# A relative-position bias built by one matmul over overlapping pieces of its table, and fillers placed around it

## The chip, the cores and the metric

One core of a Trainium2 chip runs the whole kernel. The metric is the device time of one execution in microseconds (us), lower is better. The profile is of one execution; its times are counted from the first instruction of the program.

## The reference

The input is 32 images of 16x16 pixels with 96 channels. Each image is normalised in 32 groups of three channels, then cut into windows of 16 tokens, and each window goes through attention with three heads of 32 channels and a bias that depends on the relative position of two tokens in a 4x4 grid. The result is added to the input.

```python
def attention(x, Wqkv, bqkv, Wm, bm, rel_table):      # x: (32, 16, 16, 96)
    qkv = x @ Wqkv + bqkv                              # 96 -> 288
    q, k, v = split(qkv)                               # three heads of 32
    attn = einsum('bgihd,bgjhd->bghij', q * SCALE, k)
    bias = rel_table[REL_IDX].reshape(16, 16, 3).transpose(2, 0, 1)
    attn = softmax(attn + bias)
    out = einsum('bghij,bgjhd->bgihd', attn, v)
    return out @ Wm + bm

out = x + attention(group_norm(x), ...)
```

`rel_table` has 49 rows (7x7 relative positions) of three heads. Row `REL_IDX[i, j]` is `(yi - yj + 3) * 7 + (xi - xj + 3)` for query token i at (yi, xi) and key token j at (yj, xj).

## The kernel before

The kernel treats the input as 16 tiles of 512 tokens (two images each) and runs 20 steps over them. It is a software pipeline written out by hand: each engine has its own program, a loop over the steps in which functions work on tiles of different age (`st.has(-1)` is the tile of the step before), and engines wait for each other on counted semaphores. Nothing is reordered: what stands first in an engine's program goes first, and a wait holds everything behind it on that engine.

The stages of a tile are these. SyncE loads it. TensorE transposes it (`transpose_x`) so that channels lie on partitions. VectorE takes the mean and the variance of each channel (`channel_stats`), TensorE averages them within groups (`group_stats_product`), VectorE adds the pieces up (`group_means`). The factor 1/sqrt(variance) is a power on GpSimd (`rstd`), and `shift` is minus the mean times that factor. ScalarE normalises the tile (L458). TensorE then makes q and the first head of k (`q_product`), v and the third head (`v_product`) and the second head (`k_second_head`). Scores, softmax, the product with v and the output product follow over the next steps. In step 0 the first tile's small steps (`first_rstd`) run on VectorE, except the power, which stays on GpSimd (L388).

The bias enters the scores as extra rows of the contraction: partitions 96 to 127 of `k_bd` hold, for a pair of two windows, the bias of each of 32 queries against 32 keys of each head, with -1e30 where the windows differ, and the same rows of `q_t` hold an identity. This table is made once, in the opening:

- GpSimd makes a one-hot array `rel_hot` of 49 table rows by 16 keys by 16 queries with four selections (L334); ScalarE copies it for the second window (L416).
- TensorE multiplies it with the table, one matmul of three columns (heads) for each key (`bias`, L714), after the first group product.
- In step 1, ahead of the second tile's statistics, VectorE copies the result to `k_bd` for both windows (`copy_bias`, L520).
- GpSimd masks it with two selections (`mask_bias`, L343 and L346), after the first tile's power.
- VectorE spreads it to all 16 pairs of both buffers (`spread_bias`, L531).

`keep_warm(n)` is n matmuls of a zero tile, whose result nobody reads, to give TensorE work. The order on TensorE in step 0 is: four fillers, the first tile's transposes, three fillers, its group product, the bias, the second tile's transposes, two fillers. Step 1 begins with the q product.

In step 1 GpSimd also fills `o_t` (L391) and `v_bd` (L393), behind its small steps for the second tile's normalisation (L374 to L385).

Of the kernel before, what the change touches and what calls it, by code (L numbers as in the profile page):

```python
# [30 lines left out]
ALU = mybir.AluOpType  # L31
# [3 lines left out]
P = 128  # L35
# [7 lines left out]
def build_preact_window_attention(nc, x, w_qkv, b_qkv, w_m, b_m, rel_table, out):  # L43
# [4 lines left out]
    WIN = 16  # L48
    GRID = 4
    REL = 2 * GRID - 1  # L50
    SCALE = float(D) ** -0.5
    IMG = HH * WW
    TOK = 512
# [12 lines left out]
    with ExitStack() as ctx:  # L66
# [12 lines left out]
        group_avg = sb("group_avg", [C, C])  # L79
        w_qkv_sb = sb("w_qkv_sb", [P, 3 * C])  # L80
        w_m_sb = sb("w_m_sb", [P, C])
        rel_sb = sb("rel_sb", [N_REL, H])
        rel_hot = sb("rel_hot", [N_REL, WIN, PAIR])
        zero_t = sb("zero_t", [P, 1])
        mhalf_t = sb("mhalf_t", [C, IMGS])

# [35 lines left out]
        o_tail = [bank[0:C, 0:NB // 2 * PPB * (D + 1)].rearrange("c (b j e) -> c b j e", b=NB // 2, e=D + 1)  # L122
                  for bank in (ps_q, ps_v[:, :, :].rearrange("p b t -> p (b t)"))]
        ps_k1 = ps_ok[C:P, NB // 2:NB, :].rearrange("d b t -> d (b t)")
        ps_bias = ps_s[C:P, 0:H * WIN].rearrange("q (h k) -> q h k", h=H)
        ps_g = ps_y[0:C, NB * C:NB * C + 4 * IMGS]
        g_ps = ps_g.rearrange("p (e a i) -> p a i e", e=2, a=2)
        v_ps = ps_v[:, :, D:].rearrange("p b (h d) -> p b h d", h=H)
# [14 lines left out]
        pool_zeroed = sem("pool_zeroed")  # L143
        dve_consts = sem("dve_consts")
        act_zeroed = sem("act_zeroed")
        hot_ready = sem("hot_ready")
        eye_ready = sem("eye_ready")
        bias_done = sem("bias_done")
        bias_copied = sem("bias_copied")
# [110 lines left out]
        @block.sync  # L260
        def _(sp):
            def load(st, d):
                slot = (st.s + d) % X_SLOTS
                if st.after(d - X_SLOTS):
                    sp.wait_ge(x_kept, st.n(d - X_SLOTS))
                sp.dma_start(x_in[:, slot, :].rearrange("p (b c) -> p b c", b=NB), x_dram[st.chunk(d)]).then_inc(x_loaded[slot], 16)

            def store(st, d):
                slot = (st.s + d) % Y_SLOTS
                if st.added_in_place(d):  # L270
                    sp.wait_ge(y_tail, 2)
                else:
                    sp.wait_ge(y_ready, st.n(d))
                sp.dma_start(out_dram[st.chunk(d)], y_out[:, slot, :].rearrange("p (b c) -> p b c", b=NB)).then_inc(y_stored[slot], 16)

            def spread_v(st, d):
                par = (st.s + d) % 2
                sp.wait_ge(v_copied, st.n(d))
                if st.after(d - 2):
                    sp.wait_ge(pv_done, st.n(d - 2))  # L280
                for j in range(PPB):
                    rows = slice(j * PAIR, (j + 1) * PAIR)
                    sp.dma_start(v_bd[rows, par, j, :, :, :].rearrange("k b h e -> k (b h e)"),
                                 v_sb[rows, par, :, :, :].rearrange("k b h e -> k (b h e)")).then_inc(v_spread[par], 16)

            first = x_in[:, 0, :].rearrange("p (b c) -> p b c", b=NB)
            sp.dma_start(first[:, 0:NB // 2, :], x_dram[0][:, 0:NB // 2, :]).then_inc(x_head_loaded, 16)
            sp.dma_start(first[:, NB // 2:NB, :], x_dram[0][:, NB // 2:NB, :]).then_inc(x_loaded[0], 16)
            sp.dma_start(w_qkv_sb[0:C, :], w_qkv).then_inc(weights_loaded, 16)
            sp.dma_start(rel_sb[:, :], rel_table).then_inc(rel_loaded, 16)  # L290
            load(Step(1), 0)
            sp.wait_ge(dve_consts, 4)
            sp.dma_start(w_qkv_sb[C:C + 1, :], b_qkv.rearrange("(a n) -> a n", a=1)).then_inc(weights_loaded, 16)
            sp.dma_start(w_m_sb[0:C, :], w_m).then_inc(weights_loaded, 16)
            sp.dma_start(w_m_sb[C:C + 1, :], b_m.rearrange("(a n) -> a n", a=1)).then_inc(weights_loaded, 16)
            for c in range(2, X_SLOTS):
                load(Step(c), 0)
            sp.wait_ge(act_zeroed, 3)
            sp.wait_ge(dve_consts, 6)
            for s in range(2, STEPS):  # L300
                st = Step(s)
                if X_SLOTS <= s + 1 < CHUNKS:
                    load(st, 1)
                if st.at(3):
                    sp.wait_ge(pool_zeroed, 2)
                if st.has(-2) and not st.x_stays(-2):
                    spread_v(st, -2)
                if st.has(-X_SLOTS):
                    store(st, -X_SLOTS)
            for slot in range(Y_SLOTS):  # L310
                sp.wait_ge(y_stored[slot], 16 * (CHUNKS // Y_SLOTS))

        @block.gpsimd
        def _(pool):

            nc.gpsimd.memset(ident[:, :], 0.0).then_inc(pool_filled, 1)
            nc.gpsimd.memset(group_avg[:, :], 0.5 / GROUP_CH).then_inc(pool_filled, 1)
            nc.gpsimd.memset(rel_hot[:, :, :], 0.0).then_inc(pool_filled, 1)
            nc.gpsimd.memset(mhalf_t[:, :], -0.5).then_inc(pool_filled, 1)
            pool.wait_ge(pool_filled, 4)  # L320
            nc.gpsimd.affine_select(out=ident[:, :], in_=ident[:, :], compare_op=ALU.not_equal, fill=1.0,
                                    base=0, pattern=[[-1, P]], channel_multiplier=1).then_inc(pool_consts, 1)
            avg = group_avg[:, :].rearrange("c (g e) -> c g e", e=GROUP_CH)
            nc.gpsimd.affine_select(out=avg, in_=avg, compare_op=ALU.is_ge, fill=0.0, base=0,
                                    pattern=[[-GROUP_CH, C // GROUP_CH], [0, GROUP_CH]],
# [2 lines left out]
            nc.gpsimd.affine_select(out=avg, in_=avg, compare_op=ALU.is_ge, fill=0.0, base=GROUP_CH - 1,  # L328
                                    pattern=[[GROUP_CH, C // GROUP_CH], [0, GROUP_CH]],
                                    channel_multiplier=-1).then_inc(pool_consts, 1)  # L330

            for ky in range(GRID):
                hot = rel_hot[:, ky * GRID:(ky + 1) * GRID, 0:WIN].rearrange("r k (y x) -> r k y x", x=GRID)
                nc.gpsimd.affine_select(out=hot, in_=hot, compare_op=ALU.not_equal, fill=1.0,  # L334
                                        base=-((GRID - 1 - ky) * REL + GRID - 1),
                                        pattern=[[1, GRID], [-REL, GRID], [-1, GRID]],
                                        channel_multiplier=1).then_inc(pool_consts, 1)

            def mask_bias():

# [24 lines left out]
            def step(st):  # L365
                add_residual(st)
                if st.has(0) and not st.at(0):
# [16 lines left out]
                    pool.wait_ge(rstd_steps, st.n_rstd(0, 4))  # L384
                    nc.gpsimd.tensor_tensor(shift[:, par, :], neg_mean, rstd[:, par, :], ALU.mult).then_inc(norm_ready, 1)  # L385
                if st.at(0):
                    pool.wait_ge(first_rstd_steps, 3)
                    nc.gpsimd.tensor_tensor(rstd[:, 0, :], var_eps[:, :], mhalf_t[:, :], ALU.pow).then_inc(first_rstd_steps, 1)  # L388
                    mask_bias()
                if st.at(1):  # L390
                    nc.gpsimd.memset(o_t[C:P, :, :], 1.0).then_inc(pool_zeroed, 1)  # L391
                    pool.wait_ge(pool_zeroed, 1)
# [17 lines left out]
        def _(act):  # L410
            act.wait_ge(dve_consts, 2)
            for par in range(2):
                nc.scalar.copy(k_bd[0:C, par, :, :, :].rearrange("c n h k -> c (n h k)"),
                               zero_t[0:C, :].broadcast_to([C, PAIRS * H * PAIR])).then_inc(act_zeroed, 1)
            act.wait_ge(pool_consts, 2 + GRID)
            nc.scalar.copy(rel_hot[:, :, WIN:PAIR], rel_hot[:, :, 0:WIN]).then_inc(hot_ready, 1)  # L416
            nc.scalar.copy(v_bd[:, 0, :, :, :, :].rearrange("p j b h e -> p (j b h e)"),
                           zero_t[:, :].broadcast_to([P, PPB * NB * H * (D + 1)])).then_inc(act_zeroed, 1)

# [81 lines left out]
        def _(dve):  # L501
# [13 lines left out]
            def copy_bias():  # L515

                dve.wait_ge(bias_done, 1)
                first = k_bd[C:P, 1, 0, :, :].rearrange("q h (w k) -> q h w k", w=2)
                for w in range(2):
                    last = nc.vector.tensor_copy(first[:, :, w, :], ps_bias)  # L520
                last.then_inc(bias_copied, 1)

            def spread_bias(par):

# [34 lines left out]
            def channel_stats(st):  # L559
                if st.has(0):  # L560
# [4 lines left out]
                        dve.wait_ge(xt_head, 1)  # L565
                    else:
                        dve.wait_ge(xt_done, st.n(0))
                    for i in range(IMGS):
                        if st.at(0) and i == 1:
                            dve.wait_ge(xt_done, 1)  # L570
                        last = nc.vector.bn_stats(chan_parts[:, i, :], st.x_bank(0, i)[0:C, i * IMG:(i + 1) * IMG])  # L571
# [49 lines left out]
            def first_rstd():  # L621
# [6 lines left out]
                dve.wait_ge(first_rstd_steps, 2)  # L628
                nc.vector.tensor_scalar(var_eps[:, :], var[:, :], 0.0, EPS, ALU.max, ALU.add).then_inc(first_rstd_steps, 1)

                dve.wait_ge(first_rstd_steps, 4)
                nc.vector.tensor_tensor(shift[:, 0, :], neg_mean, rstd[:, 0, :], ALU.mult).then_inc(norm_ready, 1)  # L632

# [29 lines left out]
            def step(st):  # L663
                k_last_head(st)
                if st.at(CHUNKS):
                    spread_v_low(st)
                if st.at(1):
                    copy_bias()
                channel_stats(st)
                if not st.drains():  # L670
                    scores_less_max(st)
                    reciprocals(st)
# [29 lines left out]
        def _(pe):  # L702
# [6 lines left out]
            def bias():  # L709

                pe.wait_ge(rel_loaded, 16)
                pe.wait_ge(hot_ready, 1)
                for key in range(WIN):
                    last = nc.tensor.matmul(ps_bias[:, :, key], rel_hot[:, key, :], rel_sb[:, :], start=True, stop=True,  # L714
                                            tile_position=(0, C))
                last.then_inc(bias_done, 1)

            def transpose_x(st):
                if st.has(0):
# [101 lines left out]
            def group_stats_product(st):  # L821
                if st.has(0):

                    if st.at(0):
                        pe.wait_ge(pool_consts, 2)
                    pe.wait_ge(stats_ready, st.n(0))
                    if st.after(-1):
                        pe.wait_ge(group_copied, st.n(-1))
# [39 lines left out]
            def step(st):  # L868
                if st.at(0):
                    transpose_x(st)  # L870
                    keep_warm(3)
                    group_stats_product(st)
                    bias()
                    transpose_x(Step(1))
                    keep_warm(2)
                elif st.at(1):
# [43 lines left out]
```

## Time and profile before

| what | value |
|---|---|
| time, median of two runs | 108.05 us (106.64 and 109.45) |
| profiled execution, its own time | 108.03 us |
| its span, first to last instruction | 106.3 us |
| mean granted TensorE clock | 0.984 |
| busy share of the span: TensorE | 92% |
| VectorE | 86% |
| ScalarE | 77% |
| GpSimd | 50% |

The span leaves out what lies before the first and after the last instruction. A busy share is an average over the opening, the steady steps and the end; the change is in the opening alone, which ends with the q product of step 1, some 10 us into the span.

### The profile page before, as it was taken

Reading aid. Unit: us, or ns where it says so; the run is one execution under the profiler, and the core shown is the slowest. Engines: PE = TensorE matmul, PEld = TensorE weight load, DVE = VectorE, ACT = ScalarE, POOL = GpSimd, SP = SyncE. Lnnn points to the kernel's source line nnn. Section 1 sums busy time; section 2 is a strip of 40 time slices with the busy share of each in tenths; the row PEclk is TensorE's granted clock in tenths of the full one; section 3 lists DMA queues with packets and bytes.
Section 4 is the critical chain, followed back from the end, with each engine's and each line's share of the span. In section 5 each row is a group of like instructions: output and inputs, shape, how many; then the busy total and the mean of one; then the engine's idle time right before and its main releaser. Section 6 shows DMA issues by size and latency. Waiting matters only on the chain.

```text
span 106.3 us, 3921 instructions
## 1 busy us (share of the span) xinstructions
PE 97.4 (92%) x1436; PEld 79.3 (75%) x1436; DVE 91.1 (86%) x265; ACT 81.8 (77%) x169; POOL 53.4 (50%) x124
## 2 busy tenths in 40 slices
PE   5999988799999999999999999999999999998850
PEld 5786645678787887888888787878888887777650
DVE  5757389899999999899999899999999999989950
ACT  6983569688897979697969787979797979999210
POOL 6921767353637373646465555646463646400330
PEclk9995899999999999999999999999999999999999
DMA  1750001242252554444442654442635322320025
GB/s 47 158 148 0 0 6 38 65 125 75 67 145 54 134 121 117 102 109 114 115 115 52 159 132 96 107 126 52 159 83 149 88 72 61 89 80 0 3 74 148
DMA packets 19903, 9.53 MB, mean 90 GB/s; under 512 B 17995, under 2 KB 19884, under 8 KB 19884
## 3 DMA queue, kind: packets, MB, share of 16 engines
q1 hardware_dynamic: 19884, 9.29, 35.0%
q8 instruction: 11, 0.18, 0.7%
q14 instruction: 8, 0.07, 0.2%
HBM read 3.30 MB, written 3.15 MB: 61 GB/s over the span
## 4 chain that ended last, share of the span: by engine, by line
PE 72%; DVE 10%; ACT 7%; issue 5%; POOLq 1%; POOL 1%; DVEq 0%; ACTq 0%
PE ps_y L763 12%; PE ps_q L852 11%; PE ps_v L864 11%; PE ps_s L783 11%; PE ps_ok L817 9%; PE ps_ok L795 6%; PE ps_x L734 5%; PE ps_q L707 3%; PE ps_q L849 2%; ACT v_bd L473 2%; DVE shifted L602 2%; DVE chan_parts L571 1%; DVE row_max L595 1%; DVE o_t L660 1%; PE ps_y L832 1%
## 5 line engine op out<-in xcount | busy, mean ns | idle before, releaser
L363 POOL TENSOR_TENSOR y_out<-y_sb,y_out 128x384 f32<-128x384 f32 x14 | 14.0, 1003 | 25.1 <-ACT y_sb L435 19.0
L864 PEld LDWEIGHTS ps_v<-w_qkv_sb,xn_t 128*128 128x128 f32 x128 | 17.3, 198 | 7.2 <-issue 7.2
L864 PE MATMUL ps_v<-w_qkv_sb,xn_t 128*128 128x128 f32 x128 | 17.6, 282 | 0.0
L484 ACT ACTIVATE expd<-shifted 128x384 f32<-128x384 f32 (+1 forms) x17 | 8.5, 503 | 11.0 <-DVE shifted L602 10.9
L852 PE MATMUL ps_q<-xn_t,w_qkv_sb 128*128 128x512 f32 x30 | 16.9, 644 | 0.0
L795 PE MATMUL ps_ok<-xn_t,w_qkv_sb 128*32 128x512 f32 x32 | 16.7, 604 | 0.0
L817 PE MATMUL ps_ok<-v_bd,exp_t 128*32 128x132 f32 x360 | 16.6, 277 | 0.0
L763 PE MATMUL ps_y<-w_m_sb,o_t 128*128 128x96 f32 x120 | 16.2, 278 | 0.2 <-DVE o_t L660 0.2
L458 ACT ACTIVATE xn_t<-ps_x,shift,rstd 96x256 f32<-96x256 f32 x31 | 15.7, 555 | 0.8 <-DVE shift L632 0.4
L783 PE MATMUL ps_s<-k_bd,q_t 128*32 128x96 f32 x496 | 13.6, 248 | 2.9 <-ACT k_bd L445 1.6
L763 PEld LDWEIGHTS ps_y<-w_m_sb,o_t 128*128 128x128 f32 x120 | 14.5, 191 | 1.2 <-DVE o_t L660 0.6
L783 PEld LDWEIGHTS ps_s<-k_bd,q_t 128*32 128x32 f32 x496 | 10.5, 109 | 5.2 <-issue 5.0
L817 PEld LDWEIGHTS ps_ok<-v_bd,exp_t 128*32 128x32 f32 x360 | 12.7, 108 | 0.4 <-DMA v_bd<-v_sb 0.3
L571 DVE BATCH_NORM_STATS2 chan_parts<-ps_x 96x6 f32<-96x256 f32 x31 | 11.8, 419 | 1.2 <-PE ps_x L734 0.6
L383 POOL TENSOR_TENSOR rstd<-var_eps,mhalf_t 96x2 f32<-96x2 f32 x15 | 10.7, 714 | 2.3 <-POOL var_eps L379 2.1
L495 ACT COPY k_bd<-ps_q 32x512 f32<-32x512 f32 x16 | 9.3, 580 | 2.2 <-PE ps_q L849 1.8
L445 ACT COPY k_bd<-k_t 32x128 f32<-32x128 f32 x32 | 9.4, 293 | 2.0 <-DVE k_t L545 1.4
L660 DVE STREAM_TRANSPOSE o_t<-o_n 96x512 f32<-96x512 f32 (+1 forms) x17 | 10.8, 638 | 0.0
L639 DVE TENSOR_TENSOR o_n<-ps_ok,o_rcp 96x512 f32<-96x512 f32 x15 | 10.3, 686 | 0.4 <-DVE o_rcp L611 0.2
L547 DVE STREAM_TRANSPOSE k_bd<-ps_v 32x128 f32<-32x128 f32 x32 | 9.9, 309 | 0.7
L602 DVE TENSOR_TENSOR shifted<-ps_s,row_max 128x384 f32<-128x384 f32 (+1 forms) x16 | 8.7, 545 | 1.5
L496 ACT ACTIVATE q_t<-ps_q 96x512 f32<-96x512 f32 x16 | 9.5, 593 | 0.2
(91 smaller groups left out, 160.3 us busy)
## 6 DMA issues: line engine op xcount, KB each, us to landing
out_dram<-y_out SPq DMA_DIRECT2D x16, 192.0 KB, 2.3
x_in<-in_x_dram SPq DMA_DIRECT2D x15, 192.0 KB, 2.9
v_bd<-v_sb SPq DMA_DIRECT2D x56, 49.5 KB, 2.0
x_in<-in_x_dram SPq DMA_DIRECT2D x2, 96.0 KB, 2.2
w_qkv_sb<-in_L_conv_Wqkv_dram SPq DMA_DIRECT2D x1, 108.0 KB
w_m_sb<-in_L_conv_Wm_dram SPq DMA_DIRECT2D x1, 36.0 KB
rel_sb<-in_L_conv_rel_table_dram SPq DMA_DIRECT2D x1, 0.6 KB
w_qkv_sb<-in_L_conv_bqkv_dram SPq DMA_DIRECT2D x1, 1.1 KB
```

What stands on the lines that cost most here:

```text
L363: nc.gpsimd.tensor_tensor(y_out[:, slot, :], y_sb[:, st.s % 2, :], residual_x, ALU.add).then_inc(y_ready, 1)
L383: nc.gpsimd.tensor_tensor(rstd[:, par, :], var_eps[:, :], mhalf_t[:, :], ALU.pow).then_inc(rstd_steps, 1)
L458: last = nc.scalar.activation(dst, src, ACT.Identity, bias=shift[:, par, i:i + 1], scale=rstd[:, par, i:i + 1])
L571: last = nc.vector.bn_stats(chan_parts[:, i, :], st.x_bank(0, i)[0:C, i * IMG:(i + 1) * IMG])
L602: nc.vector.tensor_tensor(shifted[:, rows, :], s_ps[part][:, rows, :], row_max[:, rows].unsqueeze(2).broadcast_to([P, (b1 - b0) * H, PAIR] ...
L660: nc.vector.transpose(o_t[0:C, par, b0 * P:b1 * P], o_n[:, b0:b1, :, :].rearrange("c b j d -> c (b j d)")).then_inc(o_ready, 1)
L763: last = nc.tensor.matmul(y_ps[:, b * C:(b + 1) * C], o[:, b, :], w_m_sb[:, :], start=True, stop=True)
L783: last = nc.tensor.matmul(pair_s.rearrange("q h k -> q (h k)"), q_t[:, par, n, :], k_bd[:, par, n, :, :].rearrange("r h k -> r (h k)"), st ...
L795: nc.tensor.matmul(ps_k1, w_qkv_sb[:, C + D:C + 2 * D], xn_t[:, par, :], start=True, stop=True, tile_position=(0, C)).then_inc(k1_done, 1)
L817: last = nc.tensor.matmul(st.o_ps(-3, part, b0, b1)[h * D:(h + 1) * D, b - b0, :, :], exp_t[:, par, b, h, :], v_bd[:, par, :, b, h, :], st ...
L852: nc.tensor.matmul(ps_q[:, :], w_qkv_sb[:, 0:C + D], xn_t[:, par, :], start=True, stop=True).then_inc(q_done, 1)
L864: last = nc.tensor.matmul(ps_v[:, b, :], xn_t[:, par, b * P:(b + 1) * P], w_qkv_sb[:, 2 * C - D:3 * C], start=True, stop=True)
```

## The change

The table is loaded as 25 overlapping pieces: piece r holds, for each of four grid rows, the 12 numbers (four positions by three heads) that begin at table row r + 7y. For a key at (ky, kx) the piece that begins at table row (3 - ky) * 7 + (3 - kx) holds the bias of all 16 queries. So the one-hot array is only 25 pieces by 32 keys (both windows), `key_hot`, made by one selection, and one matmul gives all keys by heads, windows and queries. Its result has keys on partitions; a VectorE transpose of 32x32 blocks turns it into the form of `k_bd` while it copies.

Around it the order changes. TensorE runs two fillers, the bias and one filler ahead of the first group product, in place of three fillers ahead and the bias behind it. VectorE turns the bias in step 0, ahead of the first group means; it takes the statistics of the second tile's first image ahead of the first `shift`. GpSimd masks ahead of the first power. ScalarE no longer copies the one-hot array.

```diff
+    BASES = (GRID - 1) * (REL + 1) + 1
...
-        rel_sb = sb("rel_sb", [N_REL, H])
-        rel_hot = sb("rel_hot", [N_REL, WIN, PAIR])
+        rel_win = sb("rel_win", [BASES, GRID, GRID * H])
+        key_hot = sb("key_hot", [BASES, 2, GRID, GRID])
...
-        ps_bias = ps_s[C:P, 0:H * WIN].rearrange("q (h k) -> q h k", h=H)
+        ps_bias = ps_s[C:P, 0:H * PAIR]
...
-            sp.dma_start(rel_sb[:, :], rel_table).then_inc(rel_loaded, 16)
+            rel_from_base = bass.AP(rel_table.tensor, 0, [[H, BASES], [REL * H, GRID], [1, GRID * H]])
+            sp.dma_start(rel_win[:, :, :], rel_from_base).then_inc(rel_loaded, 16)
...
-            nc.gpsimd.memset(rel_hot[:, :, :], 0.0).then_inc(pool_filled, 1)
+            nc.gpsimd.memset(key_hot[:, :, :, :], 0.0).then_inc(pool_filled, 1)
...
+            nc.gpsimd.affine_select(out=key_hot[:, :, :, :], in_=key_hot[:, :, :, :], compare_op=ALU.not_equal, fill=1.0,
+                                    base=-(BASES - 1), pattern=[[0, 2], [REL, GRID], [1, GRID]],
+                                    channel_multiplier=1).then_inc(pool_consts, 1)
...
-            for ky in range(GRID):
-                hot = rel_hot[:, ky * GRID:(ky + 1) * GRID, 0:WIN].rearrange("r k (y x) -> r k y x", x=GRID)
-                nc.gpsimd.affine_select(out=hot, in_=hot, compare_op=ALU.not_equal, fill=1.0,
-                                        base=-((GRID - 1 - ky) * REL + GRID - 1),
-                                        pattern=[[1, GRID], [-REL, GRID], [-1, GRID]],
-                                        channel_multiplier=1).then_inc(pool_consts, 1)
...
                 if st.at(0):
+                    mask_bias()
                     pool.wait_ge(first_rstd_steps, 3)
                     nc.gpsimd.tensor_tensor(rstd[:, 0, :], var_eps[:, :], mhalf_t[:, :], ALU.pow).then_inc(first_rstd_steps, 1)
-                    mask_bias()
...
-            act.wait_ge(pool_consts, 2 + GRID)
-            nc.scalar.copy(rel_hot[:, :, WIN:PAIR], rel_hot[:, :, 0:WIN]).then_inc(hot_ready, 1)
...
                 dve.wait_ge(bias_done, 1)
-                first = k_bd[C:P, 1, 0, :, :].rearrange("q h (w k) -> q h w k", w=2)
-                for w in range(2):
-                    last = nc.vector.tensor_copy(first[:, :, w, :], ps_bias)
-                last.then_inc(bias_copied, 1)
+                nc.vector.transpose(k_bd[C:P, 1, 0, :, :].rearrange("q h k -> q (h k)"), ps_bias).then_inc(bias_copied, 1)
...
-                    for i in range(IMGS):
+                    for i in range(1 if st.at(1) else 0, IMGS):
...
+                dve.wait_ge(xt_done, 2)
+                nc.vector.bn_stats(chan_parts[:, 0, :], x_banks[1][0:C, 0:IMG])
                 dve.wait_ge(first_rstd_steps, 4)
                 nc.vector.tensor_tensor(shift[:, 0, :], neg_mean, rstd[:, 0, :], ALU.mult).then_inc(norm_ready, 1)
...
-                if st.at(1):
+                channel_stats(st)
+                if st.at(0):
                     copy_bias()
-                channel_stats(st)
...
-                pe.wait_ge(hot_ready, 1)
-                for key in range(WIN):
-                    last = nc.tensor.matmul(ps_bias[:, :, key], rel_hot[:, key, :], rel_sb[:, :], start=True, stop=True,
-                                            tile_position=(0, C))
-                last.then_inc(bias_done, 1)
+                pe.wait_ge(pool_consts, 2)
+                rel_q = rel_win[:, :, :].rearrange("r y (x h) -> r h (y x)", h=H)
+                nc.tensor.matmul(ps_bias.rearrange("k (h w q) -> k h w q", h=H, w=2),
+                                 key_hot[:, :, :, :].rearrange("r w y x -> r (w y x)"),
+                                 rel_q.unsqueeze(2).broadcast_to([BASES, H, 2, WIN]), start=True, stop=True,
+                                 tile_position=(0, C)).then_inc(bias_done, 1)
...
                 if st.at(0):
                     transpose_x(st)
-                    keep_warm(3)
+                    keep_warm(2)
+                    bias()
+                    keep_warm(1)
                     group_stats_product(st)
-                    bias()
                     transpose_x(Step(1))
                     keep_warm(2)
```

## Rows read from the trace of the kernel before

**Rows 1.** The first line of the profile's page.

```profile
span 106.3 us, 3921 instructions
```

**Rows 2.** Chain of waits in the opening: start us, us, what ended last.

```profile
4.30 0.95 PE ps_q L707 x6
...
8.11 1.99 PE ps_q L849 x4
...
10.32 1.71 PE ps_v L864 x8
```

**Rows 3.** Busy time by stretch: us, PE, PEld, DVE, ACT, POOL, PEclk, DMA share, GB/s.

```profile
1.13:4.76 3.63, 3.63 (x16) 3.12 (x17) 2.94 (x7) 3.62 (x3) 3.33 (x8) 1.00 0.61 133
4.76:8.17 3.41, 2.96 (x51) 2.56 (x50) 1.95 (x13) 2.76 (x5) 1.36 (x4) 1.00 0.53 133
8.17:11.56 3.39, 3.39 (x16) 2.54 (x17) 1.83 (x7) 1.42 (x3) 0.91 (x5) 0.50 0.00 0
```

**Rows 4.** The fillers' weight loads from 4.6 to 4.9 us: ns min/median/max.

```profile
L707 PEld LDWEIGHTS ps_q<-warm_t x4: 192/256/333, 4.3 to 4.9; 128*128 128x128 f32 x4
```

**Rows 5.** Timeline of TensorE: start us, us, line, operation, shape, count.

```profile
5.71 1.14 PE L714 MATMUL ps_s<-rel_sb,rel_hot 49*32 49x3 f32 x32
6.79 0.64 PE L734 MATMUL ps_x<-ident,x_in 128*96 128x128 f32 x4
7.27 0.61 PE L707 MATMUL ps_q<-warm_t 128*128 128x128 f32 x4
...
15.69 1.13 PE L852 MATMUL ps_q<-xn_t,w_qkv_sb 128*128 128x512 f32 x2
16.66 1.05 PE L864 MATMUL ps_v<-w_qkv_sb,xn_t 128*128 128x128 f32 x8
```

**Rows 6.** Timeline of VectorE, idle time before in brackets.

```profile
5.05 0.16 DVE L577 SCALAR_TENSOR_TENSOR chan_stats<-chan_parts,chan_sq 96x4 f32<-96x4 f32 x1
5.64 0.16 DVE L619 TENSOR_REDUCE group_stats<-ps_y 96x4 f32<-96x8 f32 x1 [0.44 <-PE ps_y L832]
...
6.22 0.17 DVE L629 TENSOR_SCALAR var_eps<-var 96x2 f32<-96x2 f32 x1
...
8.95 0.96 DVE L531 COPY k_bd<-k_bd 32x1536 f32<-32x1536 f32 x1
10.38 0.16 DVE L619 TENSOR_REDUCE group_stats<-ps_y 96x4 f32<-96x8 f32 x1 [0.47 <-PE ps_y L832]
...
13.62 0.76 DVE L571 BATCH_NORM_STATS2 chan_parts<-ps_x 96x6 f32<-96x256 f32 x2 [0.56 <-PE ps_x L734]
...
14.49 0.68 DVE L575 TENSOR_SCALAR chan_stats<-chan_parts 96x4 f32<-96x4 f32 x1
```

**Rows 7.** Timeline of GpSimd, idle time before in brackets.

```profile
6.48 0.70 POOL L388 TENSOR_TENSOR rstd<-var_eps,mhalf_t 96x2 f32<-96x2 f32 x1 [1.34 <-DVE var_eps L629]
7.89 0.31 POOL L343 TENSOR_SCALAR_AFFINE_SELECT k_bd<-k_bd 32x96 f32<-32x96 f32 x1 [0.71 <-DVE k_bd L520]
8.35 0.30 POOL L346 TENSOR_SCALAR_AFFINE_SELECT k_bd<-k_bd 32x96 f32<-32x96 f32 x1
...
13.72 1.42 POOL L393 MEMSET v_bd<- 128x1584 f32 x1
```

**Rows 8.** Timeline of SyncE's queue: the issue of the table's load.

```profile
2.32 0.37 SPq L290 DMA_DIRECT2D rel_sb<-in_L_conv_rel_table_dram  x1
```

**Rows 9.** The profile's DMA parts: packets, MB, share; KB each, us to landing.

```profile
q1 hardware_dynamic: 19884, 9.29, 35.0%
...
x_in<-in_x_dram SPq DMA_DIRECT2D x15, 192.0 KB, 2.9
...
x_in<-in_x_dram SPq DMA_DIRECT2D x2, 96.0 KB, 2.2
```

**Rows 10.** All instructions of lines 783 and 547: ns min/median/max.

```profile
L783 PE MATMUL ps_s<-k_bd,q_t x496: 242/246/270, 14.0 to 96.5; 128*32 128x96 f32 x166
...
L547 DVE STREAM_TRANSPOSE k_bd<-ps_v x32: 307/309/311, 12.4 to 95.5; 32x128 f32<-32x128 f32 x32
```

More of the change, by code:

```diff
@@ L145, in build_preact_window_attention @@
         act_zeroed = sem("act_zeroed")
-        hot_ready = sem("hot_ready")
         eye_ready = sem("eye_ready")
@@ L824, in group_stats_product @@
                     if st.at(0):
-                        pe.wait_ge(pool_consts, 2)
+                        pe.wait_ge(pool_consts, 3)
                     pe.wait_ge(stats_ready, st.n(0))
```

## The prediction

> **What bounds the kernel now.** I read the chain of waits first, for the opening only, because the change touches nothing that runs after 10 us. It goes through TensorE's fillers, the first group product, VectorE's small steps, GpSimd's power, and from 8.11 us it is TensorE itself: the first q product takes 1.99 us and v takes 1.71 [rows 2]. So a shorter bias product is worth nothing by itself: it lies in 5.71 to 6.85 [rows 5], while the chain is with VectorE and GpSimd [rows 6, 7]. What the change can win or lose is (a) time in the chain ahead of q, and (b) TensorE's speed from q on.
>
> For (b) I cut the opening into stretches by granted clock. It is 0.50 (1.2 GHz) from 8.17 to 11.56 us, and TensorE is busy all 3.39 us of it [rows 3]. The column reads 1.00 from the start, but the fillers' weight loads between 4.6 and 4.9 us go from 333 ns to 192 [rows 4], so I read the opening as low too, until about 4.7. Before that rise TensorE had run 3.63 us without a break, in fillers and transposes of 128 columns. Before the fall at 8.17 it was busy 2.96 of 3.41 us [rows 3], but 1.14 us of this were 32 bias matmuls of three columns each, with transposes (0.64) and two fillers (0.61) behind [rows 5]. The engine was not idle there; it had little to stream.
>
> The price of the low stretch, from rows at either level: the same 1,024 columns of q take 1.99 us in it and 1.13 later, v takes 1.78 against 1.05 (the chain's share of v is 1.71) [rows 2, 5]. By the q ratio 3.39 us would shrink by 1.46, by halving by 1.70.
>
> The profiled execution took 108.03 us with a span of 106.3 [rows 1], so 1.7 us lie around the span; it is within 0.02 of the median, 108.05, of two runs that lie 2.8 us apart. I add to and subtract from 108.03.
>
> **The change part by part.** *GpSimd and ScalarE in the opening.* Four selections, a large fill and one ScalarE copy go, one selection on 25x32 comes. None of these engines is what the chain waits for before 6.48, and the group average that the first product needs still comes from selections that now start earlier. Zero; what hides it is the fillers, up to 5.25. The table's load stays one issue in the same place of SyncE's queue (0.37 us, [rows 8]); even if its 100 pieces cost 0.1 us more to issue, the loads behind it have slack.
>
> *Bias product ahead of the group product.* A matmul written once shows as two records (three fillers are x6 in [rows 2]). The six filler passes end at 5.25; with 192 ns each for two fewer, the bias starts near 4.9. It has 96 columns on 32: the nearest row is the scores' matmul of that shape, 246 ns [rows 10]. Overlapped, two passes add 0.25; one behind the other, 0.49; nothing if they fit in the gap ahead of the group product, whose statistics end at 5.21 [rows 6]. I take 0.12, as that gap and the last filler overlap part of it: the group means go from 5.64 to about 5.76.
>
> *The wait for the table ahead of it.* Before, the wait came after the group product. Now filler, group product and the next transposes queue behind it. The landing isn't in the trace; issued at 2.32 [rows 8], it lands at 4.5 if it takes the 2.2 us of a half tile, at 5.2 with the 2.9 us of a whole one [rows 9]. It's a small transfer, so I take 4.5: no stall. The upper end is 0.3.
>
> *The copy becomes a transpose, and sits before the group means.* VectorE's transposes of 32x128 take 309 ns [rows 10], so 96 columns should take 0.23 to 0.31. It waits for the bias (about 5.3) and ends near 5.6, before the group product comes back at 5.76. VectorE was idle for 0.44 us there [rows 6]: hidden. Without that cover it costs its 0.25.
>
> *The masks go ahead of the power on GpSimd.* The two masks took from 7.89 to 8.65, 0.76 us [rows 7]. Behind them now wait the power and so the shift, both normalisations and q. Started at about 5.75 they end at 6.5; before, the power began at 6.48 [rows 7], released by the end of the third small step that starts at 6.22 [rows 6], and that step now ends 0.12 later. So the masks cost 0 to 0.2 beyond the 0.12. I take 0.15 in all for the whole part ahead of q: it starts at 8.26.
>
> *One image's statistics ahead of the shift.* 0.38 us (half of 0.76, [rows 6]) in VectorE's idle wait for the power, which takes 0.70 [rows 7]. It needs the second tile's transposes, which now follow the group product at once: 5.8 to 6.4 if that tile, a whole one issued behind the table, has landed after 2.9 us, near 5.6. Hidden up to a landing near 6.2. Behind the shift there is then 0.38 less, and the two copies of the bias are gone too, so the spreading of the bias (0.96 us, [rows 6]) ends near 9.35 instead of 9.91. That matters only if q gets faster.
>
> *The clock.* Fillers are five in both kernels. But in the new order 32 three-column matmuls are replaced by two passes of 96 columns, and everything behind them moves up by about 1 us. TensorE then has nothing from about 7.0 (5.7, when the group product ends, plus 0.64 and 0.61 less their overlap) until q at 8.26. Whether the clock falls is the question on which the sum depends, and no row decides it. For "no fall": what preceded the fall was a sparse stretch, and the new one is denser between 4.9 and 7. The lowest run of before, 106.64, is 1.4 below the profiled execution, about what the stretch costs, as if some executions lack it. For "fall": the idle 1.2 us ahead of q.
>
> What follows without it: q and the group product shed 0.93 to 1.07 of the stretch's 2.15 us (8.17 to 10.32), v the rest. TensorE's whole saving, 1.46 to 1.70, doesn't arrive. VectorE's negation in the third tile's statistics took 0.68 us, from 14.49 to 15.17, and the GpSimd fill of v_bd runs from 13.72 to 15.14 [rows 6, 7]: it stands until the fill ends. That fill comes behind GpSimd's steps on the second tile's group means (10.38, [rows 6]), which move only with q. The group means then come at 9.5 to 9.6, past the spreading at 9.35, and the fill ends 0.8 to 0.9 earlier, the 0.15 included. The statistics would otherwise be 1.3 to 1.55 earlier, and would reach that step at about 13.0, when the fill has just begun. So 0.85 of the gain is kept if the fill holds it, 1.55 if the negation gets in first. Late next is ScalarE's sequence from the exponentials on, as before. I take 0.9: 108.03 - 0.9 = 107.1, with ends of 106.5 and 107.3.
>
> **The rivals.** *1. The low stretch stays.* The same work is slow; only the 0.15 in the head of the chain is left: 108.2. For it: the new idle time ahead of q, and an unchanged number of fillers. Against it: TensorE was hardly idle before the old fall. [...] The old trace, with 2.96 of 3.41 us busy ahead of the fall, doesn't show idleness as the only cause.
>
> *2. Slower: the bias path becomes the head of the chain.* Table, bias product, transpose and masks now run in series ahead of the power. It decides from a landing later than 4.9: at 5.2 it adds 0.3 to the 0.15. With the low stretch unchanged that's 108.5, and 108.7 if the two passes run one behind the other. For it: the landing isn't shown. Against it: 2.2 us for a transfer 20 times larger than the 100 pieces of 48 bytes. The Trainium skill, "DMA: Bandwidth & Descriptors", section "Why a DMA increments its semaphore by 16 and not by 1", says that a load runs on the largest number of engines up to 16 that divides the outer sizes: 5 for 25 rows, 7 for the old 49. An estimate by that rule: 20 pieces on an engine in place of 7, at the mean of 30 ns a packet (35.0% of 16 engines' span over 19,884 packets, [rows 9]), is 0.4 us later, a landing of 4.9 to 5.6, and this rival's time up to 108.9. No row before shows it.
>
> *3. The change doesn't do what it says: the low stretch moves.* If the fall comes later, it covers v, the second head of k and the scores: 3.39 us at half speed again, part of it hidden behind ScalarE, 108.0 to 108.7.
>
> **How the numbers follow.** Forecast (no low stretch) 0.50; rival 1 0.32; rival 2 0.10; rival 3 0.08. Predicted: 107.1, the likeliest case's own range being 106.5 to 107.3. The range of 8 in 10 takes in rivals 1 and 2 up to 108.7, and 0.2 below 106.5 for the spread of the runs: 106.3 to 108.7. Two per cent, about what a measurement of this kernel can tell from no change, is 2.16 us: below 105.9 or above 110.2. None of the cases reaches either by its own terms, but the runs lie 2.8 us apart; from the forecast's lower end I give 0.13 to faster, from rivals 2 and 3 0.06 to slower, 0.81 to within.
>
> **What would show it.** No stretch at 0.50 behind 8 us, with q in about 1.15 us: the clock step is right. A bias matmul that starts near 4.9 without a DMA as releaser: the landing is right. The power between 6.55 and 6.7: the masks' price. The negation standing until the fill's end, near 14.3: why only 0.9 is kept. I'm wrong if q still takes 2 us, if TensorE stands at the bias, or if the opening's start stays at the low level for longer.

## The result and the profile after

The new kernel took 109.68 us (median of 11 executions, 108.61 to 110.35), the kernel before 108.06 (10 executions, 106.64 to 109.71). I forecast 107.1 and a range up to 108.7. The ratio, 1.0219 (interval 1.0166 to 1.0271), leaves out executions over 1.5% above the fastest timed one of their kernel, which are five of the 10 of before and one of the 11 of the new kernel, so it sets nearly all of the new kernel against the short half of before. Over all executions the new kernel is slower by 1.5% by the medians and by 1.3% by the means (109.41 and 108.03). Below I read medians, highest and lowest times, and how many executions lie under 107.5.

The profiled execution of the new kernel is the odd one: it took 107.05 us, less than any of the 11 timed ones. Its rows show what the forecast described, and so don't show why the kernel is slower. First the page's line, the chain of waits (start, length, what), and the busy time by stretch (columns as in [rows 3]).

```profile
span 105.3 us, 3853 instructions
```

```profile
4.34 0.59 PE ps_q L701 x4
4.93 0.36 PE ps_s L708 x2
5.30 0.42 PE ps_q L701 x2
...
8.51 1.10 PE ps_q L844 x4
...
9.78 1.09 PE ps_v L859 x8
```

```profile
4.53:7.00 2.47, 2.38 (x22) 1.70 (x20) 1.87 (x10) 1.83 (x2) 0.76 (x3) 1.00 0.82 209
7.00:8.51 1.51, 0.00 (x1) 0.03 (x1) 0.90 (x6) 0.71 (x2) 0.58 (x1) 1.00 0.01 1
8.51:11.85 3.34, 3.34 (x21) 1.94 (x22) 2.02 (x5) 2.06 (x5) 1.33 (x4) 1.00 0.00 0
```

q takes 1.10 us and v 1.09, against 1.99 and 1.71 in [rows 2]; no stretch at 0.50 follows 8 us as in [rows 3]. But from 7.00 to 8.51 TensorE does nothing, and this execution shows no fall of the clock after it. Next the timelines of TensorE, VectorE and GpSimd, which answer to [rows 5], [rows 6] and [rows 7], and the table's issue, which answers to [rows 8].

```profile
4.87 0.43 PE L708 MATMUL ps_s<-rel_win,key_hot 25*32 25x96 f32 x2
...
5.64 0.24 PE L827 MATMUL ps_y<-chan_stats,group_avg 96*32 96x8 f32 x6
5.82 0.65 PE L729 MATMUL ps_x<-ident,x_in 128*96 128x128 f32 x4
6.30 0.61 PE L701 MATMUL ps_q<-warm_t 128*128 128x128 f32 x4
8.51 1.10 PE L844 MATMUL ps_q<-xn_t,w_qkv_sb 128*128 128x256 f32 x4 [1.60 <-ACT xn_t L453]
```

```profile
5.33 0.29 DVE L513 STREAM_TRANSPOSE k_bd<-ps_s 32x96 f32<-32x96 f32 x1
5.94 0.16 DVE L611 TENSOR_REDUCE group_stats<-ps_y 96x4 f32<-96x8 f32 x1 [0.32 <-PE ps_y L827]
...
6.55 0.17 DVE L621 TENSOR_SCALAR var_eps<-var 96x2 f32<-96x2 f32 x1
6.63 0.42 DVE L624 BATCH_NORM_STATS2 chan_parts<-ps_x 96x6 f32<-96x256 f32 x1
...
8.53 0.96 DVE L523 COPY k_bd<-k_bd 32x1536 f32<-32x1536 f32 x1
9.84 0.16 DVE L611 TENSOR_REDUCE group_stats<-ps_y 96x4 f32<-96x8 f32 x1 [0.35 <-PE ps_y L827]
...
13.33 1.23 DVE L567 TENSOR_SCALAR chan_stats<-chan_parts 96x4 f32<-96x4 f32 x1
```

```profile
6.24 0.30 POOL L343 TENSOR_SCALAR_AFFINE_SELECT k_bd<-k_bd 32x96 f32<-32x96 f32 x1
6.87 0.71 POOL L386 TENSOR_TENSOR rstd<-var_eps,mhalf_t 96x2 f32<-96x2 f32 x1 [0.33 <-DVE var_eps L621]
...
13.12 1.42 POOL L390 MEMSET v_bd<- 128x1584 f32 x1
```

```profile
2.33 0.37 SPq L291 DMA_DIRECT2D rel_win<-in_L_conv_rel_table_dram  x1
```

### The profile page after: what moved, and what is told of

It reads as the page before. It is cut to its first block, busy times and chain, and to the rows that moved or that the text cites. A ratio compares the mean times of both kernels' runs of the same rounds, so it can differ in the third digit from the quotient of the medians.

```text
span 105.3 us, 3853 instructions
## 1 busy us (share of the span) xinstructions
PE 95.1 (90%) x1406; PEld 77.2 (73%) x1406; DVE 91.4 (87%) x264; ACT 81.5 (77%) x168; POOL 51.4 (49%) x121
## 4 chain that ended last, share of the span: by engine, by line
PE 64%; DVE 17%; ACT 8%; issue 6%; POOLq 1%; POOL 1%; DVEq 0%; ACTq 0%
PE ps_q L847 10%; PE ps_y L758 10%; PE ps_v L859 9%; PE ps_s L778 9%; PE ps_ok L812 8%; PE ps_ok L790 5%; PE ps_x L729 5%; PE ps_q L701 3%; DVE chan_parts L563 2%; DVE shifted L594 2%; DVE o_t L654 2%; DVE k_bd L539 2%; ACT v_bd L468 2%; DVE row_max L587 2%; DVE chan_stats L567 1%
## 5 line engine op out<-in xcount | busy, mean ns | idle before, releaser
L859 PEld LDWEIGHTS ps_v<-w_qkv_sb,xn_t 128*128 128x128 f32 x128 | 16.7, 191 | 7.2 <-issue 7.2
L859 PE MATMUL ps_v<-w_qkv_sb,xn_t 128*128 128x128 f32 x128 | 17.0, 276 | 0.0
L563 DVE BATCH_NORM_STATS2 chan_parts<-ps_x 96x6 f32<-96x256 f32 x30 | 11.5, 420 | 1.0 <-PE ps_x L729 0.6
```

The lines of the kernel that those rows point to most:

```text
L859: last = nc.tensor.matmul(ps_v[:, b, :], xn_t[:, par, b * P:(b + 1) * P], w_qkv_sb[:, 2 * C - D:3 * C], start=True, stop=True)
```

## The experiments

Theory A: the time is made by where TensorE's low level lies in the opening, and that differs from one execution to the next; the new order leaves q and v at the low level in most of them. Theory B: the chain ahead of q is longer in every execution. Theory C: the table's landing varies and holds TensorE. The last column is the kernel before, run on the same chip in the same session. There are three sessions, each on another chip: b0 to e3, e4 to e7, e8 to e11. The new kernel itself has only the executions of the result.

| run | what it is | median (lowest to highest), us | under 107.5 | before: median, under 107.5 |
|---|---|---|---|---|
| b0 | before, unchanged | 107.17 (106.51 to 110.11) | 7 of 12 | 108.24, 10 of 23 |
| e1 | new form, old order | 106.74 (106.06 to 109.58) | 9 of 12 | as b0 |
| e2 | new, wide fillers | 108.86 (108.29 to 109.53) | 0 of 6 | as b0 |
| e3 | new, masks behind | 109.42 (108.06 to 109.98) | 0 of 6 | as b0 |
| e4 | new, fillers together | 109.63 (107.74 to 109.94) | 0 of 7 | 107.17, 9 of 17 |
| e5 | e1, four fillers behind | 107.30 (106.40 to 108.49) | 8 of 12 | as e4 |
| e6 | before, one filler ahead | 108.45 (106.25 to 109.36) | 1 of 6 | as e4 |
| e7 | new, table first | 109.42 (107.86 to 110.10) | 0 of 6 | as e4 |
| e8 | new, five fillers behind | 107.34 (106.75 to 108.64) | 7 of 12 | 107.45, 16 of 29 |
| e9 | e1, three fillers behind | 106.58 (106.00 to 107.19) | 12 of 12 | as e8 |
| e10 | e1, no filler behind | 109.06 (106.19 to 109.87) | 1 of 6 | as e8 |
| e11 | e8, masks behind | 107.25 (106.84 to 108.76) | 8 of 12 | as e8 |

**b0, before unchanged.** 

> The kernel before, unchanged, to see how its executions differ. Theory A (clock: TensorE's low stretch lies elsewhere in each execution, and this makes the time): the times spread over some 3 us again, from 106.6 to 109.7, and the mean granted clock of the executions goes with their time. Theory B (path: the new kernel is slower because its chain ahead of the q product is longer in every execution): the times of before are one group with noise, unrelated to the clock. Theory C (the table's landing varies): the same, as before waits for the table off the path.

Seven executions lie at 106.51 to 107.21, five at 109.12 to 110.11, none between. So the kernel before is two kernels in time, and 108.06 is a median that few executions take. The mean granted clock went with the time, but not in the direction that a low level would suggest: the five long ones all read 1.0, the short ones 0.992 to 0.998. Why that reading misleads is shown with e3.

**e1, form alone: the old order on all engines, with the new table, product and transpose.** 

> The new form of the bias (25 pieces, one matmul, VectorE transpose) in the old order on every engine: bias behind the group product, copy in step 1, masks behind the power, no early statistics. Theory A: the three-column matmuls are gone but TensorE has 0.8 us less to do ahead of q, so the low stretch stays or moves; median 107.5 to 109, spread of 3 us. Theory B: the chain ahead of q is as before, q starts at 8.1, median 108.0. Theory C: the wait for the table is off the path again, median 108.0.

```diff
-                    keep_warm(2)
-                    bias()
-                    keep_warm(1)
+                    keep_warm(3)
                     group_stats_product(st)
+                    bias()
```

(Copy, masks and the early statistics go back to their old places too.) 106.74 is below all three expectations. Nine of 12 are in the short group, so the loss is in the order, not in the form. In the profiled execution, a short one, TensorE is idle for 1.15 us ahead of q, against 1.60 in that of the new kernel.

```profile
8.53 1.10 PE L842 MATMUL ps_q<-xn_t,w_qkv_sb 128*128 128x256 f32 x4 [1.15 <-ACT xn_t L453]
```

This speaks against B only if the order's path is cheap, which e11 takes up.

**e2, wide fillers.** 

> The new kernel with wider fillers: where it has four, two and two fillers of 128 columns it has two of 512 and one of 128, one of 512, and two of 512, of about the same length in time. Theory A: TensorE reaches and keeps its higher level in all executions; spread under 1 us, median 107.0 to 107.3. Theory B and theory C: as the new kernel, 109.7, with its spread of 1.7 us.

```diff
-                        keep_warm(4)
+                        keep_warm_wide(2)
+                        keep_warm(1)
...
-                    keep_warm(2)
+                    keep_warm_wide(1)
                     bias()
                     keep_warm(1)
                     group_stats_product(st)
                     transpose_x(Step(1))
-                    keep_warm(2)
+                    keep_warm_wide(2)
```

My premise was wrong: the opening's two wide fillers (four records) alone took 3.64 us, where they and a narrow one were to take about as long as the four narrow ones, 2.08 us in the new kernel's profiled execution. So q begins 1.35 us later than in the new kernel (9.86 against 8.51).

```profile
1.13 3.64 PE L705 MATMUL ps_q<-warm_t 128*128 128x512 f32 x4 [1.13 <-DVE zero_t L498]
...
9.86 1.10 PE L850 MATMUL ps_q<-xn_t,w_qkv_sb 128*128 128x256 f32 x4 [0.33 <-ACT xn_t L453]
```

The spread is 1.2 us, where A said under 1, and q is at the high level, but the delay hides what it's worth. Inconclusive.

**e3, masks behind the power.** 

> The new kernel with the two masks behind the first power on GpSimd, as before. Theory B: the power starts up to 0.25 us earlier, median 109.4. Theory A: the 0.25 is all, and the spread of 108.6 to 110.4 stays. Theory C: no change, 109.7.

```diff
                 if st.at(0):
-                    mask_bias()
                     pool.wait_ge(first_rstd_steps, 3)
                     nc.gpsimd.tensor_tensor(rstd[:, 0, :], var_eps[:, :], mhalf_t[:, :], ALU.pow).then_inc(first_rstd_steps, 1)
+                    mask_bias()
```

109.42, none under 107.5. Its profiled execution took 109.98, so it shows what a long one looks like. Timeline of TensorE, then v's weight loads from 11.5 to 12.4 us and, for comparison, from 18 to 20 (ns min/median/max), then the busy time of the stretch with q and v in it:

```profile
7.35 1.06 PE L701 MATMUL ps_q<-warm_t 128*128 128x128 f32 x4
9.06 2.05 PE L844 MATMUL ps_q<-xn_t,w_qkv_sb 128*128 128x256 f32 x4 [0.65 <-ACT xn_t L453]
11.04 0.29 PE L827 MATMUL ps_y<-chan_stats,group_avg 96*32 96x8 f32 x6
11.26 2.08 PE L859 MATMUL ps_v<-w_qkv_sb,xn_t 128*128 128x128 f32 x8
13.27 1.55 PE L790 MATMUL ps_ok<-xn_t,w_qkv_sb 128*32 128x512 f32 x2
```

```profile
L859 PEld LDWEIGHTS ps_v<-w_qkv_sb,xn_t x6: 288/333/338, 11.3 to 12.3; 128*128 128x128 f32 x6
...
L859 PEld LDWEIGHTS ps_v<-w_qkv_sb,xn_t x8: 190/192/192, 18.0 to 19.1; 128*128 128x128 f32 x8
```

```profile
10.90:14.31 3.41, 3.41 (x17) 2.16 (x16) 1.05 (x4) 1.74 (x4) 2.11 (x6) 1.00 0.00 0
```

Everything up to the second head of k runs at the low level: q 2.05 against 1.10 in the profiled execution of the new kernel, v 2.08 against 1.16, k 1.55 against 1.04 (whole lengths on the timeline), 2.4 us in all. The clock column says 1.00 throughout: until its first change it shows nothing, as in the opening of [rows 3, 4]. So a long time beside a mean near 1.0 is read as a TensorE that rose to its high level late. (The 0.992 of this execution comes from a low stretch at its end, where TensorE has no more to do.) b0's five long executions fit that, though none of them has a trace.

**e4, the three fillers in one row, the bias behind them.** 

> The new kernel with its three fillers ahead of the group product in one row and the bias behind them, in place of two, bias, one. Theory A, sharper now (the bias matmul and the wait for q break the row of full matmuls that precedes the rise of TensorE's clock, so in most executions the rise comes only after q and v): more executions near 107 than 1 in 12, about half; median 107.3 to 108.9. Theory B (the longer chain ahead of q in every execution): as the new kernel, 109.5. Theory C (the table's landing): 109.5, perhaps 0.2 less, as the wait comes 0.4 us later.

```diff
-                    keep_warm(2)
+                    keep_warm(3)
                     bias()
-                    keep_warm(1)
                     group_stats_product(st)
```

The sharper form of A missed: 109.63, none under 107.5. The trace shows another way to a low q. The clock was high by the bias at 5.30, which took 0.43 us as in the new kernel's profiled execution, against 0.52 in e3. It fell at 8.59, when TensorE had been idle since 6.91 (1.88 us in all ahead of q), and stayed at 0.50 to 15.42. Timeline, then stretches:

```profile
6.31 0.61 PE L701 MATMUL ps_q<-warm_t 128*128 128x128 f32 x4
8.79 2.05 PE L844 MATMUL ps_q<-xn_t,w_qkv_sb 128*128 128x256 f32 x4 [1.88 <-ACT xn_t L453]
```

```profile
5.18:8.59 3.41, 1.74 (x18) 1.18 (x16) 2.05 (x10) 1.68 (x3) 1.34 (x3) 1.00 0.45 115
8.59:15.42 6.83, 6.62 (x23) 3.89 (x24) 2.25 (x7) 2.75 (x7) 3.50 (x7) 0.50 0.00 0
```

The place of the bias among the fillers made no difference; the idle stretch ahead of q may. e5, e8, e9 and e10 change the fillers in that stretch alone.

**e5, new form, old order, four fillers behind the second tile's transposes.** 

> The new form in the old order, with four fillers in place of two behind the second tile's transposes, in TensorE's idle time ahead of q. Theory A: the executions at 107.8 to 109.6 (3 of 12 without these fillers) become fewer; median 106.7, highest under 108.5. Theory B and theory C: no change from 106.74 with its three outliers; if the fillers still run when q is ready, up to 0.5 more.

```diff
                     transpose_x(Step(1))
-                    keep_warm(2)
+                    keep_warm(4)
```

No execution above 108.49, where e1 had one at 109.58: as A for the long ones. The median, 107.30, is above e1's 106.74, where A expected 106.7.

**e6, the kernel before with one filler ahead of the group product.** 

> The kernel before with one filler in place of three ahead of the group product. TensorE waits there for the statistics anyway, so the chain ahead of q is not longer. Theory A: the rise is missed in most executions, so most times are at 108.6 to 110.3, median 109.5. Theory B: no change, the share of executions near 106.8 stays at about half. Theory C: no change.

```diff
                     transpose_x(st)
-                    keep_warm(3)
+                    keep_warm(1)
                     group_stats_product(st)
```

One of 6 under 107.5 (few executions), where before had 9 of 17: less TensorE work, on a path that isn't longer (the group product begins at 5.36, as before, after 0.62 us of idle time), and a slower kernel. A's direction; its median, 108.45, is a us below the one expected. In its profiled execution (108.49) the clock is low from the start, the bias takes 1.84 us against 1.14 in [rows 5], and q runs partly at the low level without any idle time ahead of it:

```profile
9.22 1.60 PE L849 MATMUL ps_q<-xn_t,w_qkv_sb 128*128 128x256 f32 x4
```

**e7, the table's load ahead of the weights'.** 

> The new kernel with the table's load issued ahead of the weights' load, about 0.5 us earlier. Theory C: the wait goes, median 107.0 to 108.0. Theory A and theory B: no change, median 109.5.

```diff
+            sp.dma_start(rel_win[:, :, :], rel_from_base).then_inc(rel_loaded, 16)
             sp.dma_start(w_qkv_sb[0:C, :], w_qkv).then_inc(weights_loaded, 16)
-            sp.dma_start(rel_win[:, :, :], rel_from_base).then_inc(rel_loaded, 16)
```

109.42: no change. With the timelines of the new kernel and of e3, where the bias follows the fillers at 4.87 and 5.07 without a gap, this ends theory C. The profiled execution, 109.37, has a mean clock of 1.0 and, as in e3, a q at the low level behind a short wait:

```profile
9.43 2.04 PE L844 MATMUL ps_q<-xn_t,w_qkv_sb 128*128 128x256 f32 x4 [0.72 <-ACT xn_t L453]
```

**e8, the new kernel with five fillers behind the transposes.** 

> The new kernel with five fillers in place of two behind the second tile's transposes; they fill TensorE's idle stretch ahead of q (1.6 us in the profiled execution). Theory A (the idle stretch lets the clock fall, or keeps it from rising, over q and v): the times fall from 109.4 to 107.0 to 108.0, with few above 108.5. Theory B (the longer chain in every execution): no gain, 109.4, or 0.3 more where fillers still run when q is ready.

```diff
                     transpose_x(Step(1))
-                    keep_warm(2)
+                    keep_warm(5)
```

The decisive one: three more matmuls whose result nobody reads take the median from 109.68 to 107.34, with before at 108.06 and 107.45 beside them. Its profiled execution, its longest with 108.64, shows the remaining cost: the clock was still low, the fillers took 2.34 us and ended where q begins, 0.49 us after the first half of q's input was ready on ScalarE (9.01), where the new kernel's q began 0.15 after it (8.36).

```profile
7.37 2.34 PE L701 MATMUL ps_q<-warm_t 128*128 128x128 f32 x10
9.50 1.45 PE L844 MATMUL ps_q<-xn_t,w_qkv_sb 128*128 128x256 f32 x4
10.88 0.24 PE L827 MATMUL ps_y<-chan_stats,group_avg 96*32 96x8 f32 x6
11.05 1.16 PE L859 MATMUL ps_v<-w_qkv_sb,xn_t 128*128 128x128 f32 x8
```

**e9, new form, old order, three fillers behind.** 

> The new form in the old order with three fillers behind the second tile's transposes, between the two that gave 106.74 with three outliers and the four that gave 107.3 with none above 108.5. Theory A: median 106.7 to 107.1, at most one in ten above 108.5. Theory B: the same as both, 106.8 to 107.3.

The same line as in e5, with 3. All 12 executions are at 106.00 to 107.19. The median, 106.58, is just below either theory's range. This version beats before in the same session (107.45; the means are 106.57 and 107.93). The ratio, 0.998 (0.9943 to 1.0017), sees none of it, as it compares with before's short executions only: e9 doesn't lower that level, it took it in all 12. In its profiled execution TensorE is idle for only 0.37 us ahead of q:

```profile
7.07 0.89 PE L699 MATMUL ps_q<-warm_t 128*128 128x128 f32 x6
8.33 1.10 PE L842 MATMUL ps_q<-xn_t,w_qkv_sb 128*128 128x256 f32 x4 [0.37 <-ACT xn_t L453]
```

**e10, new form, old order, no filler behind.** 

> The new form in the old order without any filler behind the second tile's transposes: TensorE is idle for some 1.8 us ahead of q, as in the new kernel, but the chain ahead of q is that of before. Theory A: most executions at 108.5 to 110, median 109.0 to 109.5, as in the new kernel. Theory B: no change from 106.74.

```diff
                     transpose_x(Step(1))
-                    keep_warm(2)
```

109.06, one of 6 under 107.5: the old order becomes about as slow as the new kernel (109.68) once the idle stretch is there. The profiled execution, 109.07, shows the fall at the end of it:

```profile
8.40 1.95 PE L842 MATMUL ps_q<-xn_t,w_qkv_sb 128*128 128x256 f32 x4 [1.58 <-ACT xn_t L453]
```

```profile
5.09:8.50 3.41, 1.77 (x17) 1.14 (x17) 1.95 (x12) 2.08 (x3) 1.02 (x2) 1.00 0.44 117
8.50:11.92 3.42, 3.42 (x16) 2.57 (x17) 1.74 (x6) 1.38 (x3) 0.93 (x5) 0.50 0.00 0
```

**e11, e8 with the masks behind the power.** 

> The new kernel with five fillers behind the transposes and the masks behind the first power. With the clock out of the way this shows what the masks' place costs: theory B says 0.2 to 0.4 less than the same kernel with the masks ahead of the power; theory A has no say in that difference and expects both near 107.0 to 107.5.

107.25 against 107.34: 0.09 less, well inside the spread of either; theory B's 0.2 to 0.4 isn't seen, nor would 0.1 be.

Together, with the same form and order and 0, 2, 3 and 4 fillers behind the transposes, 1 of 6, 9 of 12, 12 of 12 and 8 of 12 are under 107.5, and the highest times are 109.87, 109.58, 107.19 and 108.49. In the new order, 2 and 5 fillers give 109.68 and 107.34. Only the first and the third of the four are from one session.

The mean clock tells two ways to a low q apart. A recorded fall of 3.41 us in some 107 us takes 0.016 off the mean: e10's profiled execution reads 0.984. A mean of 0.984 or less stands beside 17 of 36 executions of the new kernel, e3, e4 and e7 (the new order with two fillers behind the transposes) and e10 (the old order with none); beside none of 60 of e1, e5, e8, e9 and e11; beside none of 6 of e2 and one of 6 of e6; and beside 2 of the 81 of before whose mean is on record. In the new kernel they are four of 11. Its other seven, 109.01 to 110.35, read 0.991 to 1.0, which by e3's reading is a late rise; of before's 39 above 107.5, all but one read 0.99 to 1.0.

Theory A stands, with two halves: the idle stretch ahead of q lets the clock fall (e4, e10), and with less work on TensorE ahead of q it is more often still low there (e6; the traces of e3 and e7 show such executions). Fillers behind the transposes lessen both (e8, e9). The idle time alone doesn't settle an execution: with 1.60 us of it the new kernel's profiled execution kept the high level, and that of before fell with 0.23 us of it ahead of q.

## Why the prediction was wrong

**The step that failed** is the clock's: "For 'no fall': what preceded the fall was a sparse stretch, and the new one is denser between 4.9 and 7." I gave the forecast 0.50 on it and rival 1, the idle time ahead of q, 0.32. Moving the bias product ahead of the group product, and its 32 small matmuls into two, drew everything on TensorE forward and opened 1.60 us of idle time just ahead of q, where the trace of before has 0.23. e10 and e8 show that the fillers in this stretch decide, in both directions: the median is 109.06 without them, and 107.34 with five. Rival 1 had the idle time and the fall. No case had the late rise, to which the mean clock puts seven of the 11: I took the rise near 4.7 over from one trace, and named an opening that stays low for longer only among the signs of being wrong.

The Trainium skill's rule on idle gaps ("TensorE: Matmul & The Clock Gate", section "Why this matters for your kernels") points the same way: idle gaps between bursts of matmuls bring the clock down. It is about longer gaps than the 1.88 and 1.58 us ahead of q in e4 and e10, and there the clock fell all the same; here the measurement decides.

**Rival 1's price failed too**: 108.2, the old low stretch plus 0.15. I priced one fall of 3.39 us. In e3 the clock hadn't risen before the end of v, and this cost 2.4 us over q, v and k; in e4 the low stretch lasted 6.83 us.

**The base failed.** I added to 108.03 as if it were the kernel's time. With b0's own, 46 of 91 executions of before are under 107.5, and 43 at 108.2 to 110.1. The 2.8 us between the two runs shown said so; I used it for the forecast and not for the base. That some executions lack the stretch was right, but the change took executions out of the short group instead of putting them in. And the fall that I priced is rare in before: by the mean clock its long executions are nearly all late rises, so the profiled one was not typical of either group.

**The path ahead of q** was undersized in the profiled execution: q begins at 8.51, not 8.26. The bias adds 0.36 us to the chain with a filler behind it, and the group product ends in group means at 5.94, against 5.64 in [rows 6]; I took 0.12 of a range up to 0.49. The rest isn't the masks: the second one ends at 6.54, and the power, which began at 6.87 and not by 6.7, is released by VectorE's step that begins at 6.55. One trace each is thin here: b0, the kernel before again, has q at 8.51 too, as its second half tile came to be transposed only at 3.98, after a wait of 0.35 us for its load, where the first trace has 3.64.

**What held.** SyncE's issue is 0.37 as in [rows 8]. There was no wait for the table, which with e7 answers rival 2: the bias began at 4.87, so the table had landed by then, before the 4.9 to 5.6 of the estimate there. VectorE's transpose, 0.29, ends ahead of the group means; the early statistics, 0.42, lie in the wait for the power. And the follow-on: the negation stood for 1.23 us, until GpSimd's fill ended at 14.54; that step ends at 14.56 against 15.17 before, 0.6 earlier where I had said 0.8 to 0.9, as q began later. With q and v at the high level the execution took 107.05; I had said 107.1 for that case. That it comes so close is in part luck: 0.6 of the gain was there at the negation, where I had 0.85, and more came at a place that I hadn't counted (ScalarE's exponential begins at 15.22 against 16.09). It's one execution in twelve.

**Still open**: why one execution rises early and the next doesn't. Each version has one trace here, and before has two, neither of them from its long group, yet the same program gives both. The Trainium skill, "TensorE: Matmul & The Clock Gate", section "Part 1: The HAM clock gate (the 'warmup' mystery)", says that what the gate goes by isn't reset when a kernel starts, so that the place of the rise varies between runs of one kernel; the two groups of before fit that, but no run here shows the reason.

## What to carry to other kernels

Where TensorE waits for another engine's result ahead of a long product, count what it does in the wait: work that is moved forward or made shorter there leaves idle time, and the product can then run at half the clock. Fill the wait with matmuls up to the product's start and not past it (in e8's trace they held q up), and find the number by trying two or three. Before predicting, look at the single times: if they fall into groups, ask what share of executions the change moves between them, and don't price it from one trace.

## What the runs showed of the hardware

The granted clock's column shows 1.00 until its first recorded change, also where TensorE is at its low level: in e3 v's loads take 333 ns in a stretch that reads 1.00, and 192 later. The length of the weight loads is the better sign. And the cost is larger than I thought for so short a stretch: short and long executions of one kernel lie at 106.5 to 107.2 and 109.1 to 110.1 (b0), with medians 2.7% apart, though where a trace shows TensorE working at the low level, this lies in the first 16 us (e3, e4, e10).
